# Eight-head attention: two broadcast products move from VectorE to ScalarE, as activations with one factor per partition

**Trace summary.** One profiled execution on the slowest core, in us unless ns is written; L12 is line 12 of the kernel. 1 busy time (PEld: TensorE's weight loads), 2 busy tenths in 40 slices (PEclk: granted clock), 3 DMA queues, 4 the chain that ended last, 5 costly groups with the idle time before them and its releaser, 6 DMA issues. The chain is left out here.

```text
span 2172.7 us, 27976 instructions
## 1 busy us (share of the span) xinstructions
PE 1739.0 (80%) x9231; PEld 1075.0 (49%) x9235; DVE 1150.3 (53%) x1827; ACT 784.9 (36%) x1235; POOL 686.8 (32%) x481
## 2 busy tenths in 40 slices
PE   3757799999998796787769984996599999548993
PEld 1424444444445574535536662774344444337883
DVE  5685777778885576464433224555533344461103
ACT  4255344444444353583413323554011122541220
POOL 2311747888872200000011105000122344513441
PEclk9578899999999798898579995997699999768997
DMA  3001000000000000303701105004155677885444
GB/s 120 0 1 33 0 1 1 1 1 1 1 1 1 21 2 1 66 1 112 274 25 34 34 20 195 20 2 184 61 181 181 242 287 279 315 305 174 154 148 140
DMA packets 96117, 196.68 MB, mean 91 GB/s; under 512 B 18870, under 2 KB 58128, under 8 KB 95760
## 3 DMA queue, kind: packets, MB, share of 16 engines
q1 hardware_dynamic: 67552, 120.57, 15.1%
q0 software_dynamic: 22320, 74.47, 10.9%
q10 hardware_dynamic: 6144, 0.31, 0.2%
HBM read 131.61 MB, written 63.70 MB: 90 GB/s over the span
## 5 line engine op out<-in xcount | busy, mean ns | idle before, releaser
L2948 DVE COPY yb_l_gu<-y_ps_l_gu 128x1024 f32<-128x1024 f32 x78 | 95.5, 1224 | 191.8 <-PE y_ps_l_gu L2896 191.8
L1358 DVE TENSOR_REDUCE peak_l0nb<-aux_ps_l0nb 128x2 f32<-128x1024 f32 x123 | 149.7, 1217 | 78.1 <-PE aux_ps_l0nb L1128 77.9
L1283 ACT ACTIVATE probs_l0nb<-st_ps_l0nb 128x1024 f32<-128x1024 f32 x128 | 124.5, 1024 | 155.5 <-PE st_ps_l0nb L1156 155.5
L2896 PE MATMUL y_ps_l_gu<-w_up_l3w,xT_l_gu 128*128 x312 | 141.5, 597 | 6.4 <-issue 4.9
L2896 PE MATMUL y_ps_l_gu<-w_gate_l3g,xT_l_gu 128*128 x312 | 142.7, 601 | 0.6 <-ACT xT_l_gu L2919 0.6
L3044 PE MATMUL y_ps_l_down<-w_down_l3n,xT_l_down 128*128 x624 | 142.0, 381 | 0.0
L1169 PE MATMUL out_ps_l0nb<-probs_l0nb,v_l0nb 128*64 128x512 f32 x512 | 135.2, 618 | 0.0
L2562 POOL DMA_INDIRECT xb_l_gu<-xn_scratch,tokengate_l3w x39 | 37.1, 951 | 284.7 <-issue 193.1
L1387 DVE TENSOR_TENSOR total_l0nb<-probs_l0nb 128x1024 f32<-128x1024 f32 x64 | 123.6, 1931 | 4.1 <-ACT probs_l0nb L1283 3.2
L2919 ACT ACTIVATE xT_l_gu<-xT_ps_l_gu 128x256 f32<-128x256 f32 x78 | 29.7, 381 | 260.9 <-PE xT_ps_l_gu L2879 260.7
L3044 PEld LDWEIGHTS y_ps_l_down<-w_down_l3n,xT_l_down 128*128 128x128 f32 x624 | 116.4, 191 | 14.4
(11 more groups left out here) (596 smaller groups left out, 3838.3 us busy)
## 6 DMA issues: line engine op xcount, KB each, us to landing
l_y_gate<-yb_l_gu SPq DMA_DIRECT2D x39, 512.0 KB, 3.2
l_y_up<-yb_l_gu SPq DMA_DIRECT2D x39, 512.0 KB, 5.3
w_l2w<-L_ffn_w_dram SPq DMA_DIRECT2D x16, 1024.0 KB, 11.9
w_gate_l3g<-L_w_gateT_dram SPq DMA_DIRECT2D x8, 1024.0 KB, 14.4
w_up_l3w<-L_w_upT_dram SPq DMA_DIRECT2D x8, 1024.0 KB, 11.7
l_inter<-w_gate_l3g SPq DMA_DIRECT2D x16, 512.0 KB
w_down_l3n<-L_w_downT_dram SPq DMA_DIRECT2D x8, 1024.0 KB, 11.5
rows_l3o<-l_y_down SPq DMA_DIRECT2D x16, 256.0 KB, 5.8
```

What stands on the lines that cost most here:

```text
L1283: nc.scalar.activation(probs[:, p % RING, :, :], st_ps[:, j, :, :], ACT.Exp, scale=DH ** -0.5)\
L1358: nc.vector.tensor_reduce(peak2[:, u % 2, r // 2, r % 2, :], row_banks(number)[0][:, :, :], AX.X, ALU.max).then_inc(aux_empty, 1)
L2896: last = nc.tensor.matmul(y_ps[:, j, n * WIDE:(n + 1) * WIDE], xT[:, j, c * P:(c + 1) * P], w[:, ds(e, 1), c, n * WIDE:(n + 1) * WIDE].rea ...
L2948: nc.vector.tensor_copy(yb[:, at, :], y_ps[:, (q * blocks + r) % 2, 0:DOUT]).then_inc(y_evac, 1)
```

**Old kernel.**

| what | value |
|---|---|
| median of 3 runs | 2178.03 us (2176.88 to 2178.04) |
| profiled execution | 2174.98 us, span 2172.7 us |
| TensorE busy, whole span | 1739.0 us (80%), mean granted clock 0.887 |
| VectorE / ScalarE / GpSimd busy, whole span | 1150.3 / 784.9 / 686.8 us |
| stretch 400 to 450 us (in the attention loop) | PE 45.91, DVE 39.45, ACT 21.11, POOL 44.49 us, granted clock 1.00 |
| stretch 500 to 550 us | PE 46.23, DVE 39.34, ACT 20.47, POOL 44.34 us, granted clock 1.00 |
| stretch 300 to 650 us: TensorE waits for the row reduction (L1358) | 23.2 us of matmul idle time, 25 times |

**Task.**

```python
def _L0_ffn_ref(x, Wq, Wk, Ws, Wd, Wv, Wo):
    q = (x @ Wq).reshape(b, t, h, dh).transpose(0, 2, 1, 3)
    k = (x @ Wk).reshape(b, t, h, dh).transpose(0, 2, 1, 3)
    gl_v = (x @ Ws).reshape(b, t, h, e)
    wv = _topk_mask(gl_v, SEL) * jax.nn.sigmoid(gl_v)
    xv = jnp.einsum('btd,edk->btek', x, Wv)
    v = jnp.einsum('bthe,btek->bhtk', wv, xv)
    scores = jnp.einsum('bhid,bhjd->bhij', q * scale, k)
    probs = jax.nn.softmax(scores, axis=-1)
    attn = jnp.einsum('bhij,bhjd->bihd', probs, v)
    mask_o = _topk_mask((x @ Wd).reshape(b, t, h, e), SEL)
    return jnp.einsum('bthe,bthk,ekd->btd', mask_o, attn, Wo)
```

**Modification.** The spreading of the row maxima and the quotient leave VectorE. ScalarE now writes both out of PSUM as activations of kind Copy with a scale that is one number per partition: the maxima in 4 pieces of 128 columns, the quotient in 8 pieces of 64 columns. VectorE still computes the reciprocal; the same semaphores tell TensorE and GpSimd of the end, after the last piece.

```diff
@@ -1275,6 +1275,28 @@
                         act.wait_ge(slot_done, slot["scores", (2 * f - 2) * C - 1] + 1)
                     nc.scalar.activation(hi[:, f % 2, i, :], raw[:, i, :], ACT.Copy).then_inc(hi_set, 1)
 
+                def maxima(u):
+                    j = filled(act, "maxima", u)
+                    if u == 0:
+                        act.wait_ge(one_set, 4)
+                    if u >= 2:
+                        act.wait_ge(slot_done, slot["scores", (u - 1) * C - 1] + 1)
+                    for t in range(TH):
+                        last = nc.scalar.activation(less[:, u % 2, t * P:(t + 1) * P], st_ps[:, j, 0, 0:P], ACT.Copy,
+                                                    scale=less_mask[:, t:t + 1])
+                    last.then_inc(slot_empty[j], 1)
+
+                def quotient(u):
+                    j = filled(act, "turn", u)
+                    act.wait_ge(inverted, u + 1)
+                    if u >= 2:
+                        act.wait_ge(y_own, 2 * (u - 1))
+                    for t in range(TH):
+                        for h in range(2):
+                            last = nc.scalar.activation(o[:, u % 2, t, h, :], st_ps[:, j, 0, t * P + h * DH:t * P + (h + 1) * DH],
+                                                        ACT.Copy, scale=recip[:, t, h:h + 1])
+                    last.then_inc(slot_empty[j], 1)
+
                 def exp(p):
                     j = filled(act, "scores", p)
                     if p >= RING:
@@ -1317,6 +1339,7 @@
                     experts(t, out_ps[:, t % 2, :])
                 for r in range(ROWS):
                     experts(TB + r, st_ps[:, r % 4 // 2, r % 2, :])
+                maxima(0)
                 for p in range(2):
                     exp(p)
                 for g in range(GROUPS):
@@ -1332,8 +1355,13 @@
                             high_part(*which)
                         elif kind == "sums" and which[1] == 1:
                             sums(which[0])
+                        elif kind == "turn":
+                            quotient(*which)
+                        elif kind == "maxima":
+                            maxima(*which)
                 outputs(U - 1)
                 sums(U - 1)
+                quotient(U - 1)
 
             @block.vector
             def _(dve):
@@ -1363,15 +1391,6 @@
                         nc.vector.tensor_tensor(peak[:, u % 2, :].rearrange("p (h d) -> p d h", h=2)[:, 0:TH, :], peak2[:, u % 2, :, 0, :],
                                                 peak2[:, u % 2, :, 1, :], ALU.max).then_inc(combined, 1)
 
-                def maxima(u):
-                    j = filled(dve, "maxima", u)
-                    if u == 0:
-                        dve.wait_ge(one_set, 4)
-                    if u >= 2:
-                        dve.wait_ge(slot_done, slot["scores", (u - 1) * C - 1] + 1)
-                    nc.vector.tensor_tensor(less[:, u % 2, :].rearrange("p (t q) -> p t q", t=TH),
-                                            st_ps[:, j, 0, 0:P].unsqueeze(1).to_broadcast([P, TH, P]),
-                                            less_mask[:, :].unsqueeze(2).to_broadcast([P, TH, P]), ALU.mult).then_inc(slot_empty[j], 1)
 
                 def low_part(f, i):
                     dve.wait_ge(hi_set, 2 * f + 1 + (i == Q))
@@ -1395,12 +1414,6 @@
                     nc.vector.tensor_tensor(recip[:, :, :], recip[:, :, :], parts[:, :, :, 1, 0], ALU.add).then_inc(summed_up, 1)
                     dve.wait_ge(summed_up, 2 * u + 2)
                     nc.vector.reciprocal(recip[:, :, :], recip[:, :, :]).then_inc(inverted, 1)
-                    dve.wait_ge(inverted, u + 1)
-                    if u >= 2:
-                        dve.wait_ge(y_own, 2 * (u - 1))
-                    nc.vector.tensor_tensor(o[:, u % 2, :, :, :], st_ps[:, j, 0, :].rearrange("p (t h d) -> p t h d", t=TH, h=2),
-                                            recip[:, :, :].unsqueeze(3).to_broadcast([P, TH, 2, DH]), ALU.mult)\
-                        .then_inc(slot_empty[j], 1)
 
                 def collect(u):
                     f, n = divmod(u, 2)
@@ -1424,8 +1437,6 @@
                 step.done(nc.vector.tensor_tensor(wv[:, :, :], wv[:, :, :], sig, ALU.mult))
                 for r in range(ROWS + EARLY):
                     rows(r)
-                    if r == ROWS + 1:
-                        maxima(0)
                 choose(1, range(1))
                 for g in range(GROUPS):
                     u, k = divmod(g, PER)
@@ -1438,8 +1449,6 @@
                         step.done(nc.vector.tensor_tensor(mo[:, :, :], first, second, ALU.add))
                     if rows_at(2 * g + 1) is not None:
                         rows(rows_at(2 * g + 1))
-                    if k == 2 and u + 1 < U:
-                        maxima(u + 1)
                     if k == 1 and u > 0:
                         divide(u - 1)
                     if n == 1 and k < 2 and f + 1 < F:
```

**After the run.** About level: a run takes 0.31% more time than it did.

The changed kernel is slower: 2184.47 us (median of 7 runs, 2180.33 to 2187.13) against 2177.2 us for the kernel before (7 runs, 2175.47 to 2178.14). The ratio is 1.0031, 95% interval 1.0021 to 1.0040, or about +6.7 us. The profiled execution took 2183.05 us.

The account below looks back on a forecast made before the run. TensorE, busy 44 of 50 us or more, was taken as the bound, with the return of PSUM slots to it decisive. Terms 6 + 3 + 1 - 1 = +9 us gave 2187 us, range 2177 to 2197.

Parts of the forecast that it names:

- 6 + 3 + 1 - 1 us: Whole attention stage: maxima +6, quotient's late slot +3, GpSimd's late last collection +1, freer VectorE -1; sum +9 us.
- its two large terms: Attention loop: scores delayed by slower maxima, 6 us, and second scores delayed by the quotient's late PSUM slot, 3 us.
- The maxima delay the scores by 0.4 us a unit, and this stays: 6 us.: Before a unit's first scores: maxima pieces take 1.3 us against 0.69, delaying scores and all that follows, about 15 x 0.4.
- The late slot costs 0.3 us in nine units.: Second scores in nine units without slack: quotient's PSUM slot 1.1 us later, partly taken back; 0.3 us each, 3 us.
- GpSimd has room, and its later start counts only at the end of the stage, about 1 us.: End of the attention stage: GpSimd's last collection starts about 1 us later and sets the stage's end, +1 us.
- A freer VectorE returns 1 us at the start.: Start of the attention stage: VectorE, rid of the products, gives back about 1 us.
- strongest counter-case: Attention loop: pieces overlap to 0.2 us, row-reduction waits shrink 0.5 us in eight units; about 2174 us; chance of faster 0.08.

**Why the prediction was right in direction and wrong in its main term.**

The main cause of the loss: the quotient, written in eight activations, is ready about 1.1 us later. So GpSimd starts later with its collection, the spreading of the quotient over the experts, and VectorE's addition of two probability tiles, both in SBUF, cannot finish until GpSimd's operation has ended, although no semaphore ties the two. The row reduction behind that addition, and TensorE's matmuls behind the reduction, are late with it. With nothing changed but a collection that starts late (by 1.4 us, held up by eight extra activations on ScalarE) the kernel took 2184.71 us against 2177.93, ratio 1.0026 (1.0014 to 1.0038); the change itself gave 2184.47 us against 2177.2, ratio 1.0031. With nothing changed but a PSUM slot that comes back late, held back by the same eight activations, it took 2176.85 us, ratio 0.9996 (0.9983 to 1.0009). With the collection left out, the kernel with the change took 2152.1 us and the one without 2157.57 us: no loss is left.

Below, a unit is one of the 16 rounds of the attention loop. The maxima of a unit are transposed by TensorE and spread before its first scores; the turn is TensorE's transposition of the finished output, from which the quotient is formed. Each item begins with a step of the prediction, in short.

- Forecast 2187 us, range 2177 to 2197; measured 2184.47. The direction held. That the total came near is in part luck, as the sum of 6 + 3 + 1 - 1 us did not hold term by term: no run shows either of its two large terms, and a loss of about their size came by another way.
- "The maxima delay the scores by 0.4 us a unit, and this stays: 6 us." The first half was mis-sized: a single piece took 0.37 us, as estimated, but in a row they overlap more than was allowed for, so that four take 1.14 us, and the scores start 0.04 to 0.19 us later. The second half was wrong: all that follows the scores was said to shift with them, but the next event, VectorE's addition, was waiting for GpSimd. With the maxima alone on ScalarE the ratio was 1.0008 (0.9997 to 1.0019), and 12 units took 322.62 us against 322.68. With the quotient alone on ScalarE the scores started some 0.4 us later still than after the whole change (1.57 to 1.72 us behind the transposition against 1.22), and the units became no longer by it.
- "The late slot costs 0.3 us in nine units." The slot was late, and in those units the weight load of the second scores began 0.6 to 1.1 us later, their first matmul 0.3 to 0.9 us. The relief of VectorE covered it: the stretch from the turn to the next maxima became about 0.2 us shorter (6.26 to 6.08 us in a typical unit). Even without that relief, with only the slot late, it grew by only 0.1 us.
- "GpSimd has room, and its later start counts only at the end of the stage, about 1 us." This is the step that failed. Its operations of 2.3 to 3.9 us stand in VectorE's way all through the loop: a shift of about 1.07 us moves VectorE's addition, the row reduction and TensorE's next row maxima by the same 1.07 us in odd units, and in even ones the unit grows by 0.4 us. The trace of before had it: additions recorded as 1.8 to 3.1 us, each ending 1.08 us after a GpSimd operation, beside others of 1.21 us. At the end itself nothing was lost: from the maxima of unit 14 to TensorE's first transposition of the layer's result it took 57.6 us before and after (58.6 with the late collection alone).
- "A freer VectorE returns 1 us at the start." From the maxima of unit 0 to those of unit 2 it took 59.31 us instead of 60.73, so the size was about right. With the maxima alone on ScalarE it was 59.51 us, with the quotient alone 60.54. The gain comes from the first maxima: VectorE had to end a row reduction before it took them, ScalarE takes them at once, and the first scores start 1.24 us after the transposition instead of 2.48 us.
- The strongest counter-case expected pieces of 0.2 us and 0.5 us less waiting for the row reduction in eight units, 4 us in all. The pieces did take 0.22 us each in a row (1.75 us for eight). The relief between turn and maxima was 0.2 us in a unit without projections, about 1 us in all, and the collection's lateness outweighed it. With the collection left out of both kernels 12 units took 303.39 us with the change and 307.76 without, but the larger part of these 4.4 us is not that relief: it is maxima that no longer queue on VectorE behind an addition which GpSimd holds up.

The Trainium skill, page SBUF — State Buffer, section Who interferes with whom, says that VectorE and GpSimd share a pair of ports as an exclusive lock, that a VectorE instruction with two SBUF inputs contends with a GpSimd instruction that reads SBUF, and that the order of issue decides who is blocked. On the first two points this trace agrees: the addition with both inputs in SBUF waits until GpSimd ends, while the row reductions out of PSUM keep their 1.21 to 1.22 us beside a running GpSimd operation (488.85 us in the kernel before). The order of issue can be followed only where the recorded starts lie clearly apart, as at 494.62 us (GpSimd, 2.93 us) and 495.21 us (VectorE, 3.42 us) in the changed kernel.

What stays open is the sizes behind the cause. Over 12 units of the profiled executions the late collection alone lost 10.8 us, the quotient on ScalarE 7.8 and the whole change 4.3. The first of these started its collection 1.4 us late instead of 1.1 (its pieces took 2.02 us, not 1.75) and lacked VectorE's relief of 0.2 us. In the third, two even units came out 1.9 us quicker than their siblings, which is about its distance from the second. These are readings of one execution each, and no run separates the shares.

**What to carry to other kernels.**

When a product moves to another engine, follow each consumer of its result, also the one with idle time: ask which long operation of it will now lie across an operation of the engine that paces the loop. In these traces a VectorE addition recorded much longer than its siblings of the same shape (1.8 to 3.4 us against 1.21) was waiting, and what it waited for was the GpSimd operation that ended 1.08 us before its end: such a record is worth a look before a change is priced. Small pieces with a factor per partition cost 0.2 us each in a row here, and that was affordable in ScalarE's time; the 1 us later hand-over to GpSimd was not.

**What was not expected of the hardware.**

When VectorE and GpSimd start within 10 to 20 ns of each other, either can go first. In the changed kernel the same pair of operations came out both ways in one execution (timeline, units with maxima at 517.05 and 572.24 us):

```profile
520.04 2.34 POOL L1497 TENSOR_TENSOR ytmp_l0nb<-o_l0nb,mo_l0nb 128x1280 f32<-128x1280 f32 x1
520.06 3.40 DVE L1406 TENSOR_TENSOR total_l0nb<-probs_l0nb 128x1024 f32<-128x1024 f32 x1
...
575.23 3.42 POOL L1497 TENSOR_TENSOR ytmp_l0nb<-o_l0nb,mo_l0nb 128x1280 f32<-128x1280 f32 x1
575.24 1.22 DVE L1406 TENSOR_TENSOR total_l0nb<-probs_l0nb 128x1024 f32<-128x1024 f32 x1
```

First GpSimd runs in 2.34 us and VectorE's addition takes 3.40; then VectorE runs in 1.22 us and GpSimd takes 3.42. GpSimd has the earlier recorded start both times, so these starts do not tell who wins. The unit took 21.33 us from maxima to turn in the first case and 19.46 us in the second, where the kernel before takes 20.96. Two more even units, with maxima at 408.17 and 625.55 us, fell on the quick side. Such a race may be part of why the changed kernel's runs spread over 7 us and those of the kernel before, in the same comparison, over 3: in the profiled execution of the late collection alone, one of its slowest, no unit was quick. That was not tested, and in the comparison of the experiments the kernel before spread too (2169.57 to 2184.92 us, 33 runs).

Short activations out of PSUM overlap in a row: a single one of 64 columns is recorded with 329 ns, eight in a row 1.75 us, so each further one adds about 0.20 us ((1.75 - 0.33) / 7). From SBUF a single one is 333 ns and eight took 2.02 us, about 0.24 us for each further one.
